# Two-layer linear attention on one core: per-head products issued as pairs of 64-wide matmuls, with the order of unit 0, of the token transposes and of the tail changed

**Trace summary.** The page is one execution under the profiler, slowest core; times in us unless marked ns, Lnnn a source line. Parts: engine busy times, 40 slices in busy tenths (PEclk is TensorE's granted clock), DMA queues, the critical chain, the costliest instruction groups (busy, mean ns, idle before and its releaser), DMA issues.

```text
span 823.7 us, 13837 instructions
## 1 busy us (share of the span) xinstructions
PE 790.0 (96%) x4871; PEld 406.2 (49%) x4871; DVE 692.4 (84%) x1405; ACT 517.0 (63%) x1011; POOL 437.7 (53%) x432
## 2 busy tenths in 40 slices
PE   3998979999999999999999999999999999999986
PEld 2445435464555545455554545555454545555443
DVE  6897958788888998998988888997888888897984
ACT  4897754765657686784856675764766565660722
POOL 2466562563736768486672756355363545443343
PEclk9999989999999999999999999999999999999998
DMA  9857495855948658495686939396674939385642
GB/s 321 321 109 237 75 266 186 154 129 150 176 137 152 175 142 173 153 190 157 131 197 110 190 96 185 129 171 175 130 189 100 189 109 183 88 154 129 104 102 77
DMA packets 291093, 130.53 MB, mean 158 GB/s; under 512 B 261296, under 2 KB 261680, under 8 KB 291024
## 3 DMA queue, kind: packets, MB, share of 16 engines
q1 hardware_dynamic: 288288, 125.27, 66.3%
q10 hardware_dynamic: 2736, 4.39, 1.5%
HBM read 47.74 MB, written 16.88 MB: 78 GB/s over the span
## 4 chain that ended last, share of the span: by engine, by line
PE 79%; DVE 10%; ACT 4%; DMA 3%; issue 2%; POOL 1%; SPq 0%; DVEq 0%; ACTq 0%; POOLq 0%
PE ring L502 72%; PE att_ps L502 4%; DVE sb_k_or_qt L979 1%; DMA sb_ht_parts<-sb_htok 1%; ACT sb_k_or_qt L1360 1%; DMA sb_kt_or_y<-sb_kq_hi 1%; DMA sb_x<-in_x 1%; DVE ring L1057 1%; DVE sb_y_stats L1061 1%; DVE sb_row_peak L826 1%; DVE sb_q_max L1012 1%; DVE ring L1009 1%; DVE ring L1014 0%; POOL sb_v_parts L1616 0%; ACT sb_v_parts L1409 0%
## 5 line engine op out<-in xcount | busy, mean ns | idle before, releaser
L502 PE MATMUL ring<-sb_w_hi,sb_xt_parts 128*128 128x512 f16 x1024 | 309.2, 379 | 0.0
L502 PE MATMUL ring<-sb_w_lo,sb_xt_parts 128*128 128x512 f16 x512 | 194.1, 379 | 0.0
L502 PE MATMUL ring<-sb_w_hi,sb_ht_parts 128*128 128x512 f16 x512 | 158.4, 385 | 6.2 <-DMA sb_ht_parts<-sb_htok 5.8
L502 PEld LDWEIGHTS ring<-sb_w_hi,sb_xt_parts 128*128 128x128 f16 x1024 | 100.5, 98 | 125.7 <-issue 6.6
L1611 POOL TENSOR_TENSOR sb_htok<-sb_ht_parts,sb_htok 128x512 f16<-128x512 f32 x60 | 75.0, 1270 | 146.9 <-ACT sb_htok L1393 146.9
L502 PE MATMUL ring<-sb_xt_parts,sb_w_hi 128*128 128x512 f16 x496 | 147.5, 379 | 0.0
L1627 POOL TENSOR_TENSOR sb_tanh<-sb_v_or_q,sb_kq_hi 128x512 f16<-128x512 f32 x64 | 74.0, 1157 | 89.4 <-ACT sb_kq_hi L1424 88.9
L502 PE MATMUL ring<-sb_w_lo,sb_ht_parts 128*128 128x512 f16 x256 | 98.5, 385 | 0.0
L502 PE MATMUL ring<-sb_xt_parts,sb_w_lo 128*128 128x512 f16 x248 | 94.0, 379 | 0.0
L1050 DVE SCALAR_TENSOR_TENSOR sb_x<-ring,sb_down_o,sb_x 128x512 f32<-128x512 f32 x60 | 43.9, 749 | 48.7 <-PE ring L502 48.1
L502 PEld LDWEIGHTS ring<-sb_w_hi,sb_ht_parts 128*128 128x128 f16 x512 | 50.8, 99 | 66.8 <-issue 10.4
(11 more groups left out here) (230 smaller groups left out, 1481.1 us busy)
## 6 DMA issues: line engine op xcount, KB each, us to landing
out<-sb_x SPq DMA_DIRECT2D x14, 1024.0 KB, 4.5
sb_rows_now<-film_rows SPq DMA_DIRECT2D x16, 512.0 KB, 4.5
sb_x<-out SPq DMA_DIRECT2D x8, 1024.0 KB, 5.2
sb_x<-in_x SPq DMA_DIRECT2D x7, 1024.0 KB, 6.5
sb_mask_add<-mask_terms SPq DMA_DIRECT2D x15, 256.0 KB, 5.9
sb_w_stage<-in_L_cond_Wk SPq DMA_DIRECT2D x2, 1024.0 KB, 8.4
sb_w_hi<-in_L_cond_W_emb SPq DMA_DIRECT2D x1, 1536.0 KB, 12.3
sb_w_lo<-in_L_cond_W_emb SPq DMA_DIRECT2D x1, 1536.0 KB, 13.4
```

Of the source, the lines that this page charges most:

```text
L502: last = nc.tensor.matmul(out, lhs, rhs, start=(n == 0), stop=(n == len(pairs) - 1))
```

**Timings so far.**

- device time, median of 3 runs: 826.24 us (824.35 to 826.5)
- the profiled execution: 825.46 us
- its span: 823.7 us
- TensorE matmul busy: 790.0 us (96%)
- VectorE busy: 692.4 us (84%)
- ScalarE busy: 517.0 us (63%)
- GpSimd busy: 437.7 us (53%)
- granted TensorE clock: 0.992
- DMA queue q1, share of 16 engines: 66.3%

**Reference program.**

```python
xn = _ln(x, ln_w, ln_b)
q = softmax((xn @ Wq + bq) by head, axis=features)
k = softmax((xn @ Wk + bk + mask) by head, axis=tokens)
v = (xn @ Wv + bv) masked
att = jnp.einsum('bnhd,bnhl->bhdl', k, v)
y = jnp.einsum('bnhd,bhdl->bnhl', q, att)
scale, shift = split(silu(emb) @ W_emb + b_emb)
hh = _ln(y, ln2_w, ln2_b) * (1.0 + scale) + shift
return x + silu(hh) @ W_out + b_out
```

**Patch.**

- `attention`: each 128x128 product becomes two with 64 stationary columns and 64 streamed columns, one in each half of the array's columns, that write the two diagonal 64x64 quarters of the block. The off-diagonal quarters are not computed. `first_attention` (unit 0) keeps its 128x128 matmuls.
- `attend`: each product becomes two that use 64 rows of the array each (contraction over 64), 128 stationary columns and 64 streamed columns, and write two different PSUM banks. Token tiles 0 and 1 share a pair of banks, tiles 2 and 3 the next. The features of y are so in another order (evens and odds of the 64-wide groups apart); the rows of W_out and the film table are put in that order, and `attended` waits for both tiles of a pair.
- The transposes of x: the high part of the second half goes ahead of the queries', and the first half ahead of the film rows.
- Unit 0: the film table is turned inside `first_attention`, the bound of film after the last V tile, `query_sums(0)` ahead of the mask and of the output weight's scale; GpSimd does the low parts of attention ahead of `x_norm(2)`, ScalarE does half of `x_squares(2)` after the attention.
- Tail: tiles 0 and 1 go through normalisation, gate and transposes before tiles 2 and 3 are begun on VectorE; two output tiles are projected before the third transpose.

```diff
+        def y_at(t):
+            at = t % 2 * C * HALF
+            return ring_banks[:, BANKS["Y"][t // 2 * 2]:BANKS["Y"][t // 2 * 2] + 2, at:at + C * HALF]
...
             def load_w(layer, m):
+                if m == O_:
+                    rows = w_d[layer][m].rearrange("(n r j e) d -> r j e n d", n=2, r=2, j=2)
+                    for r in range(2):
+                        for j in range(2):
+                            sp.dma_start(stages[layer][m][r * HALF:r * HALF + HALF, 2 * j:2 * j + 2, :], rows[r, j]).then_inc(w_loaded[m], 16)
+                    return
...
+                if u < LAST:
+                    turn_x(u, 0)
                 load_rows(u)
                 if u < LAST:
-                    turn_x(u, 0)
+                    turn_x(u, 1, (0,))
                 turn_q(u)
                 if u < LAST:
-                    turn_x(u, 1)
+                    turn_x(u, 1, (1,))
...
+            def pairs_of_heads(c, pairs):
+                for n, (lhs, rhs) in enumerate(pairs):
+                    for j in range(2):
+                        g = slice(j * HALF, j * HALF + HALF)
+                        last = nc.tensor.matmul(att_ps[g, c, g], lhs[:, g], rhs[:, g], start=(n == 0), stop=(n == len(pairs) - 1))
+                return last
...
             def attention(u):
...
-                    last = product(att_ps[:, c, :], split_pairs(*left, *right))
+                    last = pairs_of_heads(c, split_pairs(*left, *right))
...
                 for t in range(T):
-                    out = take_bank("Y", t, u)
+                    if t % 2 == 0:
+                        take_bank("Y", t, u)
...
-                        last = product(out[:, c * P:c * P + P], [(hi, att_hi[:, c, :]), (hi, att_lo[:, c, :]), (lo, att_hi[:, c, :])])
+                        pairs = ((hi, att_hi), (hi, att_lo), (lo, att_hi))
+                        for n, (lhs, rhs) in enumerate(pairs):
+                            for j in range(2):
+                                g = slice(j * HALF, j * HALF + HALF)
+                                last = nc.tensor.matmul(y_at(t)[:, j, c * HALF:c * HALF + HALF], lhs[g, :], rhs[g, c, g], start=(n == 0), stop=(n == 2))
...
-                turn_table(0)
-                first_attention()
+                first_attention(between=lambda: turn_table(0))
...
             turn_h(0)
             turn_h(1)
             last_output(0)
+            last_output(1)
             turn_h(2)
-            last_output(1)
+            last_output(2)
             turn_h(3)
-            last_output(2)
             last_output(3)
...
             def attended(u, t):
-                here = by_head(bank("Y", t, u), u)
-                dve.wait_ge(done["Y"], 4 * u + t + 1)
-                nc.vector.tensor_tensor(here, here, wide(q_recip[:, t, :], u), ALU.mult).then_inc(y_ready, 1)
+                half = HEADS[layer_of(u)] // 2
+                here = y_at(t).rearrange("p j (s e) -> p j s e", s=half)
+                recip = q_recip[:, t, 0:2 * half].rearrange("p (j s) -> p j s", j=2).unsqueeze(3).broadcast_to([P, 2, half, C * HALF // half])
+                dve.wait_ge(done["Y"], 4 * u + t // 2 * 2 + 2)
+                nc.vector.tensor_tensor(here, here, recip, ALU.mult).then_inc(y_ready, 1)
...
-                attended(LAST, 2)
                 affine(LAST, 0)
-                y_statistics(LAST, 2)
                 centre(LAST, 1)
-                y_moments(LAST, (2,))
-                attended(LAST, 3)
                 affine(LAST, 1)
                 gate(LAST, 0)
-                y_statistics(LAST, 3)
-                centre(LAST, 2)
-                y_moments(LAST, (3,))
-                affine(LAST, 2)
                 gate(LAST, 1)
                 last_h_low(0)
+                attended(LAST, 2)
+                last_h_low(1)
+                y_statistics(LAST, 2)
+                y_moments(LAST, (2,))
+                centre(LAST, 2)
+                attended(LAST, 3)
+                affine(LAST, 2)
+                y_statistics(LAST, 3)
+                gate(LAST, 2)
+                y_moments(LAST, (3,))
                 centre(LAST, 3)
+                last_h_low(2)
                 affine(LAST, 3)
-                gate(LAST, 2)
-                last_h_low(1)
                 gate(LAST, 3)
-                last_h_low(2)
                 last_h_low(3)
```

More of the change, by code:

```diff
@@ L16 @@
 RING = 6
+HALF = P // 2
 UP = 2.0**13
@@ L80, in bank_of, with banks_of, previous_users @@
     return BANKS[name][i]
+def banks_of(name, i, unit):
+    if name == "Y":
+        return BANKS["Y"][i // 2 * 2:i // 2 * 2 + 2]
+    return (bank_of(name, i, unit),)
 PLACES = [place for u in range(UNITS + 1) for place in order(u)]
-def previous_user(place):
+def previous_users(place):
     here = PLACES.index(place)
[L88 to L91, removed]
+    users = []
+    for n in banks_of(*place):
+        for before in reversed(PLACES[:here]):
+            if n in banks_of(*before) and (before[0], before[2]) != ("Y", place[2] if place[0] == "Y" else None):
+                if before not in users:
+                    users.append(before)
+                break
+    return users
 def build(nc, x_d, emb_d, mask0_d, mask1_d, w_d, bias_d, wemb_d, cols_d, ident_d, blocks_d, out_d):
@@ L176, in build @@
         spare = sb("spare", [P, 8], F32)
-        ring = [ctx.enter_context(nc.psum_tensor(f"ring{i}", [P, 512], F32)) for i in range(RING)]
+        ring_banks = ctx.enter_context(nc.psum_tensor("ring", [P, RING, 512], F32))
+        ring = [ring_banks[:, i, :] for i in range(RING)]
         att_ps = ctx.enter_context(nc.psum_tensor("att_ps", [P, C, P], F32))
@@ L183, in bank @@
         def bank(name, i, unit):
-            return ring[bank_of(name, i, unit)][:]
+            return ring[bank_of(name, i, unit)]
+        def y_at(t):
+            at = t % 2 * C * HALF
+            return ring_banks[:, BANKS["Y"][t // 2 * 2]:BANKS["Y"][t // 2 * 2] + 2, at:at + C * HALF]
         def flat(buffer):
@@ L260, in tanh_at @@
             return tanh[:, t % 2, :] if unit == LAST else (att_ps[:].rearrange("p c n -> p (c n)"), film_ps[:])[t % 2]
-        shift_ps = {(0, K_): ring[4][:], (0, Q_): ring[5][:]}
+        shift_ps = {(0, K_): ring[4], (0, Q_): ring[5]}
         def shift_at(layer, m):
@@ L396, in turn_k, with turn_x @@
                 turn(blocks_of(kt_lo), k_lo, k_lo_ready, 4 * (u + 1), kt_lo_ready)
-            def turn_x(u, j):
+            def turn_x(u, j, which=range(2)):
                 sp.wait_ge(done["V" if u in Q_FIRST else "Q"], 4 * u + 2 * j + 2)
-                for out, source, ready, turned in ((xt_hi, flat_x[0], xp_hi_ready, xt_hi_ready), (xt_lo, flat_x[1], xp_lo_ready, xt_lo_ready)):
+                halves = ((xt_hi, flat_x[0], xp_hi_ready, xt_hi_ready), (xt_lo, flat_x[1], xp_lo_ready, xt_lo_ready))
+                for out, source, ready, turned in [halves[n] for n in which]:
                     turn(out[:, 2 * j:2 * j + 2].rearrange("p t c m -> p (t c) m"), source[:, 2 * j * D:2 * (j + 1) * D],
@@ L489, in take_bank @@
             def take_bank(name, i, unit):
-                before = previous_user((name, i, unit))
-                if before is not None:
-                    stage, n, owner = before
+                users = previous_users((name, i, unit))
+                for stage, n, owner in users:
                     pe.wait_ge(freed_by(stage, owner), 4 * owner + n + 1)
+                if users:
+                    pass
                 elif unit == 0 and name == "K":
@@ L583, in turn_table @@
                     for c in range(C):
-                        last = nc.tensor.matmul(film_ps[film_part[n], c * P:c * P + P], table[:, c, :], ident[:], start=True, stop=True)
+                        out = film_ps[film_part[n], :].rearrange("b (j c e) -> b c j e", j=2, c=C)[:, c]
+                        last = nc.tensor.matmul(out, table[:, c, :], ident[:], start=True, stop=True)
                 last.then_inc(table_turned, 1)
@@ L627, in attention, with first_attention @@
                     left, right = (k_parts, v_parts_t) if layer_of(u) == 0 else (v_parts_t, k_parts)
-                    last = product(att_ps[:, c, :], split_pairs(*left, *right))
+                    last = pairs_of_heads(c, split_pairs(*left, *right))
                 last.then_inc(att_summed, 1)
-            def first_attention():
+            def first_attention(between):
                 pe.wait_ge(kt_hi_ready, 16)
@@ L635, in first_attention @@
                 for tiles in (range(T - 1), (T - 1,)):
+                    if tiles[0]:
+                        between()
                     pe.wait_ge(v_lo_ready, tiles[-1] + 1)
@@ L679, in with_v @@
                         turn_film(0)
-                    elif i == 2:
+                    elif i == 3:
                         bound_film(0)
@@ L824, in find_peak @@
                 rows = row_peak[:, layer, m, :]
-                dve.wait_ge(w_loaded[m], 16 * (layer + 1))
```

(57 more changed lines are left out.)

**After the run.** New time over old: 0.9827, so faster.

| | before | after |
|---|---|---|
| device time, median | 825.3 us (824.17 to 826.5, 4 runs) | 810.98 us (809.88 to 812.25, 4 runs) |
| ratio | | 0.9827, 95% interval 0.9803 to 0.985 |
| span of the profiled execution | 823.7 us | 808.1 us |

What follows compares the result with a forecast made beforehand. The prediction took TensorE to bound the kernel, with a period of 46.8 us. From 826 us it took 29 for the matmuls, added 5 for waits and took 8 for the ends: 794 us, range 776 to 818 us.

Steps and rivals of the forecast that it cites:

- The matmul term: Attention and attend in each unit: 96 pairs at some 37 ns in place of 56 ns, 1.8 us a unit, 29 us.
- the loss to waits: Steady units: little slack before TensorE wants x's last transposes and the low queries; 0.3 us a unit, 5 us, taken off.
- turning x's high half ahead buys back 1.4 us: Transposes of x in steady units: issuing the high half earlier regains about 1.4 us of the little slack left.
- The 8 us at the two ends: Start and tail of the kernel: a gain of 8 us, about 3 us in unit 0 and about 5 us in the tail.
- 3 us for unit 0: Unit 0: VectorE comes to y sooner, saving about 3 us of TensorE's 5.8 us wait for the first turned h.
- the 5 us for the tail: Tail: the first transpose of h need not come behind the statistics of tiles 2 and 3, about 5 us.
- The way to the other side: Pairs in attention and attend: each half costs nearly 56 ns, 86 us more, about 904 us; chance of slower 0.11.

**Why the direction was right and the size was not.**

**The main cause of the gain is that the half-size matmuls run two at a time.** The records of the two matmuls of a pair start 3 to 4 ns apart. Attention's pairs start every 32 ns and attend's every 29 ns, where one 128x128 matmul started every 56 ns. With the change to the next group counted in, attention's 96 matmuls take 1.64 us, 34 ns a pair, and attend's 1.51 us, 31 ns a pair. With both pairings kept and every order of before put back, the kernel took 809.04 us (ratio 0.9802, 0.9788 to 0.9817), against 810.98 us for the whole change (0.9827, 0.9803 to 0.985): as far as the runs can tell, the pairing is the entire gain. Attention in pairs alone brought 6.6 us (818.43 us), and the whole change with attention put back to 128 columns brought 10.6 us (814.44 us).

**The matmul term, 1.8 us a unit and 29 us in all, was a little low.** The forecast took 37 ns for a pair, after an example of four float32 matmuls that share the array, and counted attention in all 16 units, though unit 0 keeps its 128x128 matmuls. Measured between starts, a unit without a wait takes 44.80 us in place of 46.80: 2.0 us a unit, 31.1 us in all. The Trainium skill, "TensorEngine Tiling (Array Packing)", under "Key Properties", says that different tiles of the array can load weights and multiply in parallel. The trace agrees: pairs start every 29 to 32 ns, though one of their weight loads takes 95 to 113 ns on average. The same page of the Trainium skill says under "Restrictions" that tiling by columns turns the fast weight load off. The weight loads of attention's pairs, with 64 columns, took 113 ns on average, those of attend's, which split rows and keep 128 columns, 95 ns, and those of attention before, 128x128, 98 ns; that fits, and attend's pairs are also the quicker ones. In busy us and mean ns, two lines of the changed kernel and one of the kernel before:

```profile
L651 PEld LDWEIGHTS att_ps<-sb_kt_or_y,sb_v_parts 128*64 128x64 f16 x768 | 12.8, 113 | 4.0 <-issue 4.0
L702 PEld LDWEIGHTS ring<-sb_att_lo,sb_k_or_qt 64*128 64x128 f16 x512 | 22.8, 95 | 0.0
L502 PEld LDWEIGHTS att_ps<-sb_kt_or_y,sb_v_parts 128*128 128x128 f16 x384 | 22.0, 98 | 2.3 <-issue 0.7
```

**The step that failed is the loss to waits: 5 us were taken off, and 15.5 us of the 31.1 us did not arrive.** The forecast looked for waits only at the transposes of a steady unit, sized them at 0.3 us a unit, and put VectorE's load in the steady units at nothing. TensorE was 96% busy before, but the engines behind it had less slack than the 2.0 us a unit that it gave up, and where that slack lay differed by stretch:

- Units 2 to 8: 7.1 us of 12.0 us lost, 1.6 us in unit 4 and 5.0 us in units 6 and 7. In unit 4 VectorE is busy for 45.86 us of 48.67 us and sets the period: it was 48.66 to 48.69 us whether attention, attend or both were in pairs, attention was cut to one pass or the transpose of the low queries left out, and 49.12 us before. Only less work for VectorE moved it: with the statistics of y taken over a quarter of the features (0.4 us less for each tile) it fell to 47.95 us. The same cut took 2.0 us off unit 6 and 1.2 us off unit 7, units 2 to 8 came down by 4.5 us, and the kernel to 801.86 us.
- Units 8 to 14: 5.0 us of 12.0 us lost. Here the DMA queue is the main cause. Ten transposes a unit (k, h, x, q) go through it in bursts; the share of the DMA engines is full (1.11) for the 19 us up to attend and 0.00 for 8 us soon after it. Attend waited for the low queries. In the unit read closely their transpose was issued 8.0 us after the start of attention, 1.5 us later than before and 2.1 us after its data were complete, and was wanted 0.9 us earlier. Without that transpose the period fell to TensorE's own work, 44.80 us, in five of the six units, 4.8 of the 5.0 us came back, and the kernel took 805.12 us. Cutting VectorE's work by 1.6 us a unit gained only 1.8 us in these six units.
- Start to unit 2: 2.7 us of 3.1 us lost, ahead of one wait. TensorE reached the output projection of unit 0 earlier and waited 8.0 us in place of 5.8 us for turned h, which landed at about 114 us in both kernels.
- Unit 14 to the end: 0.7 us of 4.0 us lost.

**That turning x's high half ahead buys back 1.4 us was wrong.** It moved the wait from x to the queries. With it attend waits for q in five of the six units 8 to 14 (4.2 us); with both pairings and the old orders the keys' projections wait for x in five of six (3.5 us). The stretch took 273.8 us with it, 272.7 us without, one trace each. The forecast also gave every transpose 4.5 to 4.8 us from issue to landing. In the unit of the kernel before that it looked at, the last x took 3.1 to 3.5 us and landed 1.0 us or a little more before it was wanted at 658.0 us, and the low queries took 4.4 us and landed 1.2 us before they were wanted at 655.3 us. TensorE now comes 2.0 us sooner to the one and 0.9 us sooner to the other.

**The 8 us at the two ends did not come.** The forecast took 3 us for unit 0, reasoning that VectorE comes to its y sooner. That brought 0.5 us at the issue of h's transposes, and they landed no sooner; the DMA engines' share was 1.01 between the issue and the landing in both kernels. Before:

```profile
99.71 1.92 SPq L378
101.75 11.63 DMA sb_ht_parts<-sb_htok
```

and after:

```profile
99.18 1.79 SPq L404
101.09 13.01 DMA sb_ht_parts<-sb_htok
```

Unit 2 starts at 163.3 us with the new orders and at 162.0 us with the pairs and the old ones. Of the 5 us for the tail, the trace shows 0.7 us: from unit 14's attention to the end the new orders took 84.5 us and the old ones, with the pairs, 85.2 us. With the pairs and the old orders TensorE waited 4.7 us ahead of its transposes of h:

```profile
PE att_ps L812 <- DVE sb_kt_or_y L1136: 2.7, 1, 2.7
PE film_ps L812 <- DVE sb_kt_or_y L1136: 2.0, 1, 2.0
```

With the new orders 0.3 us of that is left, and TensorE waits instead for ScalarE's and VectorE's splitting of the turned h, 1.0 us ahead of an earlier output tile and 1.45 us ahead of each of the last two:

```profile
PE ring L532 <- ACT sb_ht_parts L1583: 2.5, 2, 1.4
PE ring L532 <- DVE sb_ht_parts L1252: 1.4, 1, 1.4
```

**The way to the other side, halves that do not overlap, did not happen**, as the 29 to 32 ns between pairs show.

A theory formed after the result fell as well: that one loop past TensorE, of 45.3 to 46.3 us, bounds every unit. Attention cut to one of three passes took about 14 us more of TensorE's time away, and 8.8 us of it arrived (802.19 us), where that theory allowed 5 us at most.

What stays open is how the lost time of units 6 and 7 splits. There the changed kernel waited 1.86 and 1.43 us ahead of the output projection, for turned h, and in unit 6 1.63 us for a freed bank, and with less VectorE work 0.61, 0.29 and 0.88 us. Unit 6 takes 48.64 us, longer than the 47.62 us before. Part of the wait for the bank comes with the new layout: two tiles of y now share a pair of banks, and a bank is free only when VectorE has read the second tile too, some 0.7 us after the first. No run took that layout alone.

**What to carry to other kernels.**

A block-diagonal product, such as one of attention heads of 64 or less, is worth issuing as pairs of 64-wide matmuls in the two halves of the array's columns or rows, even with only 64 streamed columns: here 29 to 32 ns from pair to pair against 56 ns, and some 0.1 us lost at each change from 128x512 matmuls to pairs. When an engine that is 96% busy is relieved, count the slack of each chain behind it in each stretch before the saving is booked: here VectorE at 92 to 95% in units 3 to 6 and a DMA queue that is full for 19 us and idle for 8 held back most of what was lost, and half of the saving was lost. Where a queue works in bursts, reordering its entries can move the wait from one reader to the next, as it did here; taking one entry out removed it. Issuing an entry in the idle part was not tried.

**What the hardware showed that was not expected.**

- Pairs of matmuls with 64 rows each (two banks) start every 29 ns and pairs with 64 stationary columns every 32 ns, closer to half of 56 ns than the 37 ns assumed, though the number of weight loads doubled.
- The change between forms costs time of its own: a group of pairs starts 0.31 us after the last 128x512 matmul, where a group of 128x128 matmuls started 0.22 us after it. Twice a unit, that is 0.2 us of the 2.2 us that the lengths of the products promise.
- The issue of a DMA transpose is not of constant length. For the high queries, the same amount of data each time, it took from 1.91 to 3.21 us in units 8 to 14 of the changed kernel, with a median of 3.05 us, and 1.91 us as a median before. The order of what stands ahead in the queue is the likely reason, but no run separates it.
